# Cross-attention probabilities turned on VectorE and regrouped through DRAM instead of turned on TensorE

## What was changed

TensorE's transposes of the probabilities go, except for the last two batches of each cross-attention. VectorE transposes blocks of 32 by 32 in place (`flip`) into `halves`, a store takes the whole of it (512 KB) to a DRAM buffer, and four gathers of 128 KB with pieces of 1 KB bring it back in the order that `weigh` needs. The SyncE queue issues these; the context loads move partly to the ScalarE queue. `weigh` works two batches behind and `merge` three; `vb` and the reciprocals get four buffers for it. Keys, turned keys and values get PSUM banks of their own (6 and 7 for the keys of the first, 6 and 7 for keys and turned keys of the second, 4 for values), and some pairs of copies on ScalarE become one. In VectorE's order both `flip` instructions of a batch stand ahead of the row maxima of the next batch.

```diff
+        WEIGH_AHEAD, MERGE_AHEAD, LATE = -2, -3, 2
+        stored = [sem(f"bounce_stored{p}") for p in range(2)]
+        regrouped = [sem(f"regrouped{p}") for p in range(2)]
+        bounce = [nc.dram_tensor(f"bounce{i}", [P, 4 * KW2 * 4 * T], F32, kind="Internal").ap() for i in range(2)]
...
+            def regroup(l, n, k, j, it):
+
+                q = xs[l]
+                n1, _, j1, _ = ahead(n, k, j, it, -1)
+                if there(n1) and not late(n1, j1):
+                    p = j1 % 2
+                    sp.wait_ge(stored[p], 16 * (pairs(l, n1, j1) + 1))
+                    after(sp, q["pvw"], batch(n1, j1) - 1)
+                    for a in range(4):
+                        sp.dma_start(probT[p][T * a:T * a + T].rearrange("k g w i q -> k g (w i q)"),
+                                     bounce[p].rearrange("(g k) (a x) -> a k g x", k=T, a=4)[a]).then_inc(regrouped[p], 16)
+                if late(n, j):
+                    return
+                p = j % 2
+                sp.wait_ge(q["flip"], 2 * batch(n, j) + 2)
+                after(sp, regrouped[p], 64 * pairs(l, n, j))
+                sp.dma_start(bounce[p], halves[p].rearrange("p a w i q -> p (a w i q)")).then_inc(stored[p], 16)
...
-                def turns(n, k, j, it, w):
-
-                    if not there(n):
...
-                    for i in range(4):
-                        ins = nc.tensor.transpose(bank[4][:, i * P:i * P + P], prob[j % 2][:, i, w * P:w * P + P], ident)
-                    ins.then_inc(q["turnw"], 1)
...
+                def slot(n, k, j, it):
                     scores(n, k, j, it)
...
+                    project(n, k, j)
+                    turn_late(n, k, j)
+                    if l == 1:
+                        turn_queries(n, j)
+                        turn_keys(n, k, j, it)
+                    keys(n, k, j, it)
                     weigh(n, k, j, it)
...
+                    values(n, k, j, it)
...
+                def flip(n, k, j, it, w):
+
+                    if not there(n) or late(n, j):
                         return
                     b = batch(n, j)
...
+                    dve.wait_ge(q["probs"], 4 * b + 4)
+                    after(dve, stored[j % 2], 16 * pairs(l, n, j))
+                    V.transpose(halves[j % 2][:, :, w, :, :].rearrange("p a i q -> p i a q"),
+                                prob[j % 2][:, :, w * P:w * P + P].rearrange("p i (a r) -> p i a r", r=T)).then_inc(q["flip"], 1)
...
+                def slot(n, k, j, it):
+                    merge(n, k, j, it)
+                    follows = there(n) and not (isinstance(n, int) and n == 0)
+                    if j == OUT_SLOT - 1 and follows:
+                        join(n - 1, k ^ 1)
+                    if l == 1 and not (isinstance(n, int) and n == -1 and j == QB - 2):
                         norm(n, k, j, it)
...
+                    flip(n, k, j, it, 0)
+                    flip(n, k, j, it, 1)
                     maxima(n, k, j, it, 0)
+                    if j == OUT_SLOT and follows:
+                        added(n - 1)
+                    maxima(n, k, j, it, 1)
+                    turned_late(n, k, j)
                     shares(n, k, j, it)
...
                     if l == 1:
+                        sums(n, k, j, it)
```

More of the change, by code:

```diff
@@ L255, in perceiver_block @@
         vb = [ar.take(KW2, D) for _ in range(2)]
+        vb += [sb(f"vb{i}", [P, KW2, D]) for i in (2, 3)]
+        halves = [sb(f"turned_probs{i}", [P, 4, KW2, 4, T]) for i in range(2)]
         kraw = [[ar.take(KW2, D) for _ in range(QB)] for _ in range(2)]
@@ L268, in perceiver_block @@
         assert ar.at < 21024
-        probT = [ar.take(KW2, 4, P) for _ in range(2)]
+        probT = [ar.take(4, KW2, 4, T) for _ in range(2)]
         parts_of = ar.take(P)
@@ L281, in perceiver_block @@
         rowsum = [xsmall[:, 8 + 4 * i:12 + 4 * i] for i in range(2)]
-        rcp = [xsmall[:, 16 + 4 * i:20 + 4 * i] for i in range(2)]
+        rcp = [xsmall[:, 32 + 4 * i:36 + 4 * i] for i in range(QB)]
         rowmax = [xsmall[:, 24 + 4 * i:28 + 4 * i] for i in range(2)]
@@ L310, in there, with late, pairs, keyed @@
             return not isinstance(n, int) or 0 <= n < NT
+        def late(n, j):
+            return isinstance(n, int) and n == NT - 1 and j >= QB - LATE
+        def pairs(l, n, j):
+            return (QB * NT - LATE) // 2 * l + QB // 2 * n + j // 2
+        def keyed(v):
+            return v.rearrange("p (a w r) -> p w a r", a=4, w=KW2)
         def batch(n, j):
@@ L406, in perceiver_block, with biases, after, slots @@
         block = ctx.enter_context(nc.Block())
+        def biases(t):
+            return bank[(1, 2, 0, 3)[t // 2]][:, D * (t % 2):D * (t % 2) + D]
+        def after(eng, sem, value):
+            if not isinstance(value, int) or value > 0:
+                eng.wait_ge(sem, value)
+        def slots(eng, slot, first, last=None, alone=2):
+            for s in range(first, 0 if last is None else last):
+                slot(s // QB, s // QB % 2, s % QB, None)
+            if last is not None:
+                return
+            for k in range(2):
+                for j in range(QB):
+                    slot(k, k, j, None)
+            with eng.Fori(1, (NT - alone) // 2) as it:
+                for k in range(2):
+                    for j in range(QB):
+                        slot(2 * it + k, k, j, it)
+            for k in range(alone):
+                for j in range(QB):
+                    slot(NT - alone + k, k % 2, j, None)
+        def quads(eng, body):
+            for k in range(2):
+                body(k, k, True)
+            with eng.Fori(1, NT // 2 - 1) as it:
+                for k in range(2):
+                    body(2 * it + k, k, True)
+            for k in range(2):
+                body(NT - 2 + k, k, k == 0)
+        def tiles(eng, body):
+            for k in range(EB):
+                body(k, k, 0, 2)
+            with eng.Fori(1, ROUNDS - 1) as it:
+                for k in range(EB):
+                    body(EB * it + k, k, it, 2)
+            for k in range(LAST):
+                body(NTILE - LAST + k, k, ROUNDS - 1, min(2, LAST - 1 - k))
         @block.sync
@@ L441, in cross_loads @@
                     expert_results(0)
[L442 to L447, removed]
+                    sp.wait_ge(xs[l]["kw"], QB * KW2)
+                    sp.wait_ge(xs[l]["dc"], QB)
+                    load_ctx(l, 0, 2)
+                slots(sp, lambda n, k, j, it: regroup(l, n, k, j, it), 0, NT * QB)
+            def regroup(l, n, k, j, it):
[9 more added lines that the diff above has]
+                if late(n, j):
+                    return
+                p = j % 2
+                sp.wait_ge(q["flip"], 2 * batch(n, j) + 2)
+                after(sp, regrouped[p], 64 * pairs(l, n, j))
+                sp.dma_start(bounce[p], halves[p].rearrange("p a w i q -> p (a w i q)")).then_inc(stored[p], 16)
             def expert_traffic(l):
@@ L515, in _ @@
             sp.wait_ge(out_stored, 16 * PIECES)
[L517 to L562, removed]
         @block.tensor
@@ L603, in turn_last_keys, with keys @@
                     ins.then_inc(q["lastkeys"], 1)
[L606 to L620, removed]
+                def keys(n, k, j, it):
                     n2, k2, j2, pair = ahead(n, k, j, it, KEYS_AHEAD[l])
@@ L624, in keys, with turn_keys @@
                         return
[L625 to L628, removed]
+                    b2 = batch(n2, j2)
+                    pe.wait_ge(q[f"ctx{k2}"], 16 * (pair + 1))
+                    for w in range(KW2):
                         if l == 0:
[L630 to L636, removed]
+                            after(pe, q["kc"], KW2 * (b2 - 1) + w + 1)
+                        elif w == 0:
+                            after(pe, q["kc"], b2)
+                        for c in range(KC):
+                            if l == 0:
+                                o, a, v = bank[6 + w][:, 0:S], wkv[l][:, c, w * P:w * P + P], ctxb[k2][:, c, j2 * S:j2 * S + S]
+                            else:
+                                o, a, v = bank[6][:, w * D:w * D + D], ctxb[k2][:, c, j2 * S + w * P:j2 * S + w * P + P], wkv[l][:, c, 0:D]
+                            ins = mm(o, a, v, start=(c == 0), stop=(c == KC - 1))
+                        ins.then_inc(q["kw"], 1)
+                def turn_keys(n, k, j, it):
                     n2, k2, j2, pair = ahead(n, k, j, it, TURN_AHEAD)
@@ L640, in turn_keys, with turn_queries, values @@
                         return
-                    emptied_before(n, k, j, w, "turned")
-                    pe.wait_ge(q["krope"], batch(n2, j2) + 1)
+                    b2 = batch(n2, j2)
+                    after(pe, q["tc"], b2)
+                    pe.wait_ge(q["krope"], b2 + 1)
+                    for w in range(KW2):
+                        for c in range(KC):
```

(188 more changed lines are left out.)

116 lines of the change are left out of this document (33 added, 83 removed).

## What the kernel has to compute

```
q = _split_heads(query @ Wq + bq)
k = _split_heads(key @ Wk + bk)
v = _split_heads(value @ Wv + bv)
scores = jnp.einsum('bhqd,bhkd->bhqk', q, k) / jnp.sqrt(jnp.asarray(HS, q.dtype))
scores = scores + mask * -1000000000.0
attn = jax.nn.softmax(scores, axis=-1)
out = jnp.einsum('bhqk,bhkd->bhqd', attn, v)
```

## The kernel as it stood

| what | value |
|---|---|
| median time of three runs | 1049.71 us (1045.27 to 1049.87) |
| span of the profiled execution | 1044.2 us |
| PE busy | 907.7 us (87%) |
| DVE busy | 563.7 us (54%) |
| ACT busy | 464.8 us (45%) |
| POOL busy | 339.2 us (32%) |
| mean granted clock of TensorE | 0.944 |
| context load of 1028 KB, issue to landing | 5.1 us |
| expert row load of 129 KB, issue to landing | 4.8 us |

### Profiler output for the unedited kernel

One profiled execution on the slowest core, in us unless ns is written; L12 is line 12 of the kernel. 1 busy time (PEld: TensorE's weight loads), 2 busy tenths in 40 slices (PEclk: granted clock), 3 DMA queues, 4 the chain that ended last, 5 costly groups with the idle time before them and its releaser, 6 DMA issues.

```text
span 1044.2 us, 24853 instructions
## 1 busy us (share of the span) xinstructions
PE 907.7 (87%) x8814; PEld 752.9 (72%) x8814; DVE 563.7 (54%) x1772; ACT 464.8 (45%) x1377; POOL 339.2 (32%) x388
## 2 busy tenths in 40 slices
PE   4999999978895799999986788999988665999993
PEld 3677777755584799999964566777765545999992
DVE  3666666542384711111178597778884575633334
ACT  2777767743343123233324566767766552010110
POOL 1411112000210611111143587877782441511111
PEclk9999999998998899999988799999999795999997
DMA  8211117200000789888460110011000000899984
GB/s 243 90 43 43 43 40 209 76 2 1 1 1 1 307 334 371 323 330 323 171 212 0 41 43 20 24 43 41 0 1 2 1 2 22 315 375 337 335 305 136
DMA packets 55781, 135.86 MB, mean 130 GB/s; under 512 B 16712, under 2 KB 36432, under 8 KB 46864
## 3 DMA queue, kind: packets, MB, share of 16 engines
q1 hardware_dynamic: 51952, 124.48, 33.8%
q0 software_dynamic: 3744, 10.26, 2.5%
HBM read 117.34 MB, written 17.38 MB: 129 GB/s over the span
## 4 chain that ended last, share of the span: by engine, by line
PE 67%; DVE 15%; POOL 5%; issue 4%; DMA 3%; ACT 3%; SPq 3%; DVEq 0%; POOLq 0%; ACTq 0%
PE lower L1067 14%; PE upper L1077 11%; PE upper L662 8%; PE upper L633 8%; PE upper L698 5%; PE lower L684 3%; PE upper L715 3%; PE upper L841 2%; PE upper L735 2%; POOL xslot L2147 1%; PE upper L1040 1%; PE upper L644 1%; DVE x L1977 1%; POOL arena L2017 1%; SPq L429 1%
## 5 line engine op out<-in xcount | busy, mean ns | idle before, releaser
L1067 PEld LDWEIGHTS lower<-arena 128*128 128x128 f32 x1472 | 171.3, 192 | 5.4 <-DVE arena L1914 3.2
L1067 PE MATMUL lower<-arena 128*128 128x128 f32 x1472 | 172.1, 275 | 2.5 <-DVE arena L1914 1.7
L1077 PE MATMUL upper<-arena 128*128 128x256 f32 x552 | 126.4, 379 | 0.0
L2153 POOL DMA_INDIRECT ytok<-arena,dest x46 | 44.1, 959 | 243.4 <-DVE arena L1928 221.8
L662 PE MATMUL upper<-wkv,arena 128*128 128x256 f32 x512 | 121.4, 379 | 0.0
L1077 PEld LDWEIGHTS upper<-arena 128*128 128x128 f32 x552 | 101.5, 190 | 12.0
L1423 ACT ACTIVATE arena<-lower,arena 128x128 f32<-128x128 f32 x184 | 52.5, 368 | 127.2 <-PE lower L1067 127.2
L662 PEld LDWEIGHTS upper<-wkv,arena 128*128 128x128 f32 x512 | 94.0, 190 | 11.2
L698 PE MATMUL upper<-const,arena 128*128 128x128 f32 x512 | 79.7, 279 | 6.8 <-ACT arena L1229 6.2
L698 PEld LDWEIGHTS upper<-const,arena 128*128 128x128 f32 x512 | 59.2, 142 | 28.4 <-issue 12.4
L633 PE MATMUL upper<-wkv,arena 128*128 128x256 f32 x256 | 71.7, 414 | 5.2 <-ACT arena L1166 4.9
(11 more groups left out here) (249 smaller groups left out, 1737.7 us busy)
## 6 DMA issues: line engine op xcount, KB each, us to landing
arena<-in_ew_dram SPq DMA_DIRECT2D x69, 1024.0 KB, 7.5
arena<-in_ctxT_dram SPq DMA_DIRECT2D x16, 1028.0 KB, 5.1
arena<-in_ew_dram SPq DMA_DIRECT2D x23, 512.0 KB, 8.2
xslot<-zero SPq DMA_DIRECT2D x2, 2967.0 KB, 18.6
arena<-xslot SPq DMA_DIRECT2D x46, 129.0 KB, 4.8
xn<-ytok SPq DMA_DIRECT2D x8, 256.0 KB, 4.2
outT<-ytok SPq DMA_DIRECT2D x8, 256.0 KB, 4.9
x<-in_x_dram SPq DMA_DIRECT2D x1, 1024.0 KB, 5.7
```

What stands on the lines that cost most here:

```text
L1067: ins = mm(bank[1 + half][:, i * P:i * P + P], ew[k][:, at:at + P], exT[k % 2][:, c, :], start=(c == 0), stop=(c == KC - 1))
L1077: ins = mm(bank[4 + k % 2][:, 0:D], eh[k % 2][:, i, :], ew[k][:, at:at + D], start=(i == 0), stop=(i == nh - 1))
L2153: G.indirect_dma_start(out=ytok[l], out_offset=bass.IndirectOffsetOnAxis(ap=dest[k][:, 0:1], axis=0), in_=eys[k], in_offset=None).then_inc ...
```

## A guess before measuring

It took VectorE's loop, at 5.3 us a batch, to bound the first cross-attention and VectorE the second: 1049.7 - 20 (first) - 4 (second) + 4 (drains), about 1030 us, range 1008 to 1053.

## Measured

Slower: a run takes 1.4% more time than it did.

The kernel with the change takes 1063.72 us (median of 4, 1059.58 to 1066.43), beside 1048.7 us for the kernel before in the same rounds: a ratio of 1.0138, 95% interval 1.01 to 1.0176. It is slower. The profiled span grows from 1044.2 to 1062.3 us.

What follows compares the result with a forecast made beforehand.

Steps and rivals of the forecast that it cites:

- TensorE is the limit of the first cross-attention before: First cross-attention, kernel before: TensorE busy 176.94 of 180 us, the chain only its instructions, a batch every 5.91 us.
- PE alone could go at 4.9 us a batch, 5.1 with the projection: First cross-attention: without 1.03 us of turns for 30 of 32 batches, TensorE alone would need about 4.9 to 5.1 us.
- VectorE's loop, put at 5.3 us a batch: First cross-attention: exponentials, two transposes (1.4 us) and half the maxima make some 4.5 us; with joins, period put at 5.3.
- The DMA loop hurts only if store and gather each need over 6 us: Store, wait, four gathers, wait, two buffers: only if each needs over 6 us does a period exceed 6 us.
- The rival: Strongest way to slower: DMA loop period over 6 us, VectorE's second stage slows, about 1060 us; slower had chance 0.19.
- Second cross-attention: VectorE becomes the limit, 4 us of gain: Second cross-attention: 0.9 us a batch leaves PE, 0.7 comes onto VectorE, near 187 of 210 us; 4 us gain allowed.
- Drains, put at 4 us together: Ends of both cross-attentions: weighing two batches later lengthens both drains by about 4 us together.
- the expected 20 us: First cross-attention: 0.6 us less a batch for 32 batches, about 20 us of gain.

## Afterwards

### Why the prediction was wrong

The prediction was about 1030 us, faster, with a range up to 1053 us; measured were 1063.72 us, 1.4% slower. The main cause is the round trip through DRAM. As written, it is a loop on one queue, slower than the TensorE work that it replaced: with the store and the gathers left out and all else kept, the kernel takes 1042.81 us (0.9961 of the kernel before), and the first cross-attention ends 23.6 us earlier. The step that failed is the price of this loop: it was taken to hurt only if store and gather each needed over 6 us, and it took 6.55 us a batch although they landed in 3.8 and 3.1 us.

- **TensorE is the limit of the first cross-attention before.** Right: it was busy for 176.94 of 180 us, and the chain held nothing else.
- **PE alone could go at 4.9 us a batch, 5.1 with the projection.** Too low. PE's transposes of the probabilities, the turns, took 1.03 us of 5.91, but with both other limits removed (no trip, VectorE's transposes behind the maxima) PE alone sets a slot of 5.27 us, and some 5.5 us with the projection. The keys' matmuls grew from 1.74 to 1.93 us and the values' from 1.73 to 1.92: they now follow the scores and the weighing, which use 32-row or 32-column tiles, instead of the full-size turns. In the one slot in four where the keys follow the full-size output projection, they still take 1.73 us. So leaving out 1.03 us saved 0.64. Why a group costs 0.2 us more behind such tiles was not tried.
- **VectorE's loop, put at 5.3 us a batch.** The price of the transposes was right (1.30 us for two, forecast 1.4). The mechanism held in one slot of four only, and the size was off. Without the trip a batch takes 5.68 us on average: 5.28 in an ordinary slot, where PE is the limit, and 6.9 in the slot with the join, where exponentials, merge, join, transposes and maxima follow one another. With the transposes moved behind the maxima as well, the average is 5.5 us. This order costs 1.3% once the trip is out of the way; with the trip in place, moving them gave 1.0101 instead of 1.0138 of the time before, within the overlap of the intervals.
- **The DMA loop hurts only if store and gather each need over 6 us.** This is the step that failed and that turned the sign. Neither did: in the first cross-attention they land in 3.8 and 3.1 us (medians). With two buffers, a store and a gather of 6 us each were reckoned as the work of two batches. In the SyncE queue's order a store comes after the gathers of the batch before, and these wait for that batch's store: one batch for the landing of a store plus four issues of 0.43 us. That is 5.6 us in an undisturbed turn, already above PE's 5.27, and 6.55 us on average, with turns in which the issue of the gathers took up to 2.9 us or a context load ran beside the store. The rival's own figure for a loop of over 6 us, about 1060 us, came close to the measured 1063.72 us, but by a condition that was not met: that is luck. The landing times on a page are no period; which wait stands ahead of which issue in the queue's program is.
- **The context loads were not counted as part of that loop.** One such load of 1 MB every fourth batch runs beside a store, which then takes 5.0 to 7.6 us instead of 3.8; such a turn takes 7.6 to 9.4 us. With the loads cut to an eighth, the first cross-attention ended 15.6 us earlier with the trip, but only 2.3 us earlier without it. So some 13 of the trip's 23.6 us are contention between the two, and not context that is late by itself. By the Trainium skill, page "DMA: Bandwidth & Descriptors", section "Queues, rings and completion order", SyncE's and ScalarE's queues are served by the same 16 engines, in turn. The trace agrees as far as it goes: issuing the context loads from the other queue did not keep them out of the stores' way, with a store of 6.75 us behind a load issued at 147.73 us.
- **Second cross-attention: VectorE becomes the limit, 4 us of gain.** The first half was right (its busy time in the same 210 us went from 164.84 to 177.81 us). The gain wasn't there: the stage took 259.8 us, 3.2 more than before. Four batches in its middle went from 28.0 to 28.6 us, one early block of four from 27.4 to 30.7 us, and the end after the next to last addition took 3.8 us more, while its beginning and its last but one block were some 3 us shorter each. Leaving out the trip changed little (259.1 us); with the trip out, moving the transposes behind the maxima gave 27.8 us for four batches and 250.2 us for the stage. Here the order decides, not DRAM. Nor does the granted clock explain it: over the stage it was 0.96 before, 0.92 after and 0.91 in the run that took 250.2 us.
- **Drains, put at 4 us together.** Under-sized: from the next to last residual addition to the last, 6.4 us became 11.3 us in the first cross-attention and 6.5 became 10.3 us in the second, 8.7 us together. Counted from one addition earlier the second lost only 0.6 us, and both together 6.4 us. Without the trip the first still took 8.9 us: weighing and merging of the last batches come one after another.

What became of the expected 20 us can be laid out from the runs. The kernel before takes 1.0; without PE's turns, without the trip and with the transposes behind the maxima it takes 0.983, some 18 us of gain. VectorE's order as written takes 1.3% of it back, the trip another 1.8% (0.9961 to 1.0138), and the sum is a loss.

Open is whether a loop of this trip with more buffers would keep ahead of PE: it was not tried. Issuing the store ahead of the gathers with the same two buffers took 1068.67 us, as the store then waited for the gathers' landing.

### What to carry to other kernels

When a transfer replaces engine work in a pipeline, write its queue's program down as a loop, with every wait and every issue in order, and compare one turn with the engine's period; a mere latency that is "hidden two batches ahead" isn't hidden if the next issue stands behind the wait. Add the transfers that already run beside it, above all the big ones that come every few turns. And look for the next limit before pricing a removal: here three loops of 5.3 to 5.7 us lay just under the 5.9 us that was to be cut.

### What the runs showed of the hardware

- Issuing one 128 KB gather costs the SyncE queue 0.43 us, four of them 1.73 us, nearly half the store's landing time of 3.8 us; in 6 of 23 groups the four took 2.7 to 2.9 us.
- Between 60 and 205 us of the kernel after, a store of 512 KB lands in 3.3 us at best and in 7.6 us at worst; with small context loads the worst is 5.2 us.
- A group of eight 128x128 matmuls costs 0.2 us more right behind matmuls on 32-row or 32-column tiles (1.93 us, against 1.74 us behind full-size turns and 1.73 us behind the full-size projection), so taking out the turns from between them saved 0.64 us of their 1.03.
- A 32x32 block transpose of 128x512 in fp32 costs VectorE 0.69 us, as much as a copy of that size out of PSUM (0.68 us).
